# Last layer norm of the last pair tile by tile, shared by VectorE and ScalarE, with four stores

### Which function is being tuned?

```python
def _layernorm(x, axis=-1, eps=1e-05):
    m = jnp.mean(x, axis=axis, keepdims=True)
    v = jnp.var(x, axis=axis, keepdims=True)
    return (x - m) / jnp.sqrt(v + eps)

# _L0_gnn_ref: attention over columns, product with adj, bias, relu
# _L1_gnn_ref: two 256x256 kernels per batch, masked and normalised by row,
#              mixed to K; then
#   out = einsum('bnm,bmd->bnd', K, v); return einsum('bnd,ed->bne', out, W_O)
x = _layernorm(x + _L0_gnn_ref(x, wq, wk, adj, bm), axis=-1)
x = _layernorm(x + _L1_gnn_ref(x, adj, W_lang, W_grav, W_V, W_O, gate, log_sigma), axis=-1)
```

### What does the change do?

In the last step, VectorE takes the statistics, a copy and the aggregation of a tile right behind that tile's residual, and behind those of tile k the product -mean * rstd of tile k-1 (`o_shift`). GpSimd makes the sum and the power for each tile by itself. ScalarE normalises tiles 0 to 2 as o * rstd + o_shift, VectorE normalises tile 3 once these are done, and four stores of one tile each replace two stores of two tiles. The earlier pairs are as before.

```diff
-        turn_y, turn_o = sb("turn_y", [1]), sb("turn_o", [1])
+        turn_y, turn_o = sb("turn_y", [1]), sb("turn_o", [4])
+        o_shift = sb("o_shift", [4])
...
             pipeline(step)
-            store(PAIRS - 1)
-            sp.wait_ge(s["stored"], 32 * PAIRS)
+            for k in range(4):
+                sp.wait_ge(s["normed"], 2 * PAIRS - 1 + k)
+                sp.dma_start(out_v[PAIRS - 1, k // 2, :, k % 2:k % 2 + 1, :], o[:, k:k + 1, :]).then_inc(s["stored"], 16)
+            sp.wait_ge(s["stored"], 32 * PAIRS + 32)
...
             pipeline(step)
+            for k in range(3):
+                act.wait_ge(s["o_shift_done"], k + 1)
+                act.activation(o[:, k, :], o[:, k, :], ACT.Identity, bias=o_shift[:, k:k + 1],
+                               scale=o_rstd[:, k:k + 1]).then_inc(s["normed"], 1)
...
+            def o_mean_tile(pair, k):
+                dve.wait_ge(s["o_stat_done"], 4 * pair + k + 1)
+                dve.tensor_scalar(turn_o[:, k:k + 1], o_stat[:, k, 0:1], 1.0, None, ALU.mult)
+                dve.bn_aggr(o_mv[:, k, :], o_stat[:, k, :]).then_inc(s["o_mv_done"], 1)
+
+            def o_shift_tile(pair, k):
+                dve.wait_ge(s["o_rstd_done"], pair + k + 1)
+                dve.wait_ge(s["o_mv_done"], pair + k + 1)
+                dve.scalar_tensor_tensor(out=o_shift[:, k:k + 1], in0=o_mv[:, k, 0:1], scalar=-1.0,
+                                         in1=o_rstd[:, k:k + 1], op0=ALU.mult, op1=ALU.mult)\
+                    .then_inc(s["o_shift_done"], 1)
+
+            def o_norm_last(pair, k):
+                dve.wait_ge(s["o_rstd_done"], pair + k + 1)
+                dve.wait_ge(s["o_mv_done"], pair + k + 1)
+                dve.wait_ge(s["normed"], 2 * pair + k)
+                dve.tensor_scalar(o[:, k, :], o[:, k, :], o_mv[:, k, 0:1], o_rstd[:, k:k + 1],
+                                  ALU.subtract, ALU.mult).then_inc(s["normed"], 1)
...
                 for k in range(4):
                     residual(k)
+                    if not l0:
+                        o_stat_tile(p, k)
+                        o_mean_tile(p, k)
+                        if k > 0:
+                            o_shift_tile(p, k - 1)
 
             setup0()
             pipeline(step)
-            for k in range(4):
-                o_stat_tile(PAIRS - 1, k)
-            o_mean(PAIRS - 1)
-            o_norm(PAIRS - 1, 0)
-            o_norm(PAIRS - 1, 1)
+            o_norm_last(PAIRS - 1, 3)
...
             pipeline(step)
-            o_power(PAIRS - 1)
+            for k in range(4):
+                pool.wait_ge(s["o_mv_done"], PAIRS + k)
+                pool.tensor_tensor(o_var[:, k:k + 1], o_mv[:, k, 1:2], eps[:, k:k + 1], ALU.add)\
+                    .then_inc(s["o_var_done"], 1)
+                pool.wait_ge(s["o_var_done"], PAIRS + k)
+                wait(pool, s["normed"], 2 * PAIRS - 2)
+                pool.tensor_tensor(o_rstd[:, k:k + 1], o_var[:, k:k + 1], exponent[:, k:k + 1], ALU.pow)\
+                    .then_inc(s["o_rstd_done"], 1)
```

More of the change, by code:

```diff
@@ L182, in build @@
             dgr_done sg_done kl_done k_done kt_mm kt_hi_done kt_lo_done o_mm o_done o_stat_done
-            o_mv_done o_var_done o_rstd_done normed""".split()
+            o_mv_done o_var_done o_rstd_done o_shift_done normed""".split()
         s = {n: sem(n) for n in names}
@@ L882, in o_stat_tile @@
                 dve.bn_stats(o_stat[:, k, :], o[:, k, :]).then_inc(s["o_stat_done"], 1)
+            def o_mean_tile(pair, k):
[14 more added lines that the diff above has]
+                                  ALU.subtract, ALU.mult).then_inc(s["normed"], 1)
             def o_mean(pair):
                 dve.wait_ge(s["o_stat_done"], 4 * pair + 4)
-                dve.tensor_scalar(turn_o[:], o_stat[:, 3, 0:1], 1.0, None, ALU.mult)
+                dve.tensor_scalar(turn_o[:, 0:1], o_stat[:, 3, 0:1], 1.0, None, ALU.mult)
                 for k in range(4):
```

### Where does the old version spend its time?

One profiled execution on the slowest core, in us unless ns is written; L12 is line 12 of the kernel. 1 busy time (PEld: TensorE's weight loads), 2 busy tenths in 40 slices (PEclk: granted clock), 3 DMA queues, 4 the chain that ended last, 5 costly groups with the idle time before them and its releaser, 6 DMA issues.

```text
span 1056.0 us, 19673 instructions
## 1 busy us (share of the span) xinstructions
PE 1022.2 (97%) x7189; PEld 697.6 (66%) x7189; DVE 793.9 (75%) x2318; ACT 658.3 (62%) x1267; POOL 386.2 (37%) x340
## 2 busy tenths in 40 slices
PE   7988999999999999999999999999999999999995
PEld 4464848667584866758486775848677584857662
DVE  4776677868877786887778687777868777786766
ACT  2657566675766667575666757576675757666432
POOL 0334325163442516344251625425162542515200
PEclk9998999999999999999999999999999999999998
DMA  7010131413123141312314130231413023131211
GB/s 264 35 61 20 21 101 41 121 41 81 41 61 100 41 120 41 84 39 61 101 41 121 41 89 33 61 100 41 120 41 88 34 61 100 41 80 41 41 41 41
DMA packets 85233, 72.05 MB, mean 68 GB/s; under 512 B 64144, under 2 KB 64656, under 8 KB 83088
## 3 DMA queue, kind: packets, MB, share of 16 engines
q1 hardware_dynamic: 85136, 70.79, 23.0%
HBM read 21.50 MB, written 16.78 MB: 36 GB/s over the span
## 4 chain that ended last, share of the span: by engine, by line
PE 69%; DVE 9%; ACT 7%; issue 6%; POOL 1%; POOLq 0%; DVEq 0%; ACTq 0%
PE bank L254 21%; PE bank L256 21%; PE bank L255 21%; ACT t_hi L671 3%; PE bank L338 3%; ACT a_g L666 2%; DVE t_lo L1069 2%; DVE a_l L1102 2%; PE bank L261 1%; DVE h L968 1%; DVE xw_lo L910 1%; ACT att_hi L700 1%; PE bank L478 1%; DVE vb L1054 1%; DVE vb L1077 1%
## 5 line engine op out<-in xcount | busy, mean ns | idle before, releaser
L1289 POOL TENSOR_TENSOR att_lo<-att,att_hi 128x512 f16<-128x512 f32 x128 | 148.5, 1160 | 346.9 <-ACT att_hi L584 346.9
L254 PE MATMUL bank<-xw_hi,att_hi 128*128 128x257 f16 x512 | 140.4, 274 | 1.2 <-DVE wvo_lo L858 1.0
L254 PE MATMUL bank<-ht_hi,z_hi 128*128 128x256 f16 x512 | 139.6, 273 | 0.0
L255 PE MATMUL bank<-ht_lo,z_hi 128*128 128x256 f16 x512 | 139.6, 273 | 0.0
L256 PE MATMUL bank<-ht_hi,z_lo 128*128 128x256 f16 x512 | 139.6, 273 | 0.0
L256 PE MATMUL bank<-xw_hi,att_lo 128*128 128x257 f16 x512 | 139.4, 272 | 0.0
L255 PE MATMUL bank<-xw_lo,att_hi 128*128 128x257 f16 x512 | 139.1, 272 | 0.0
L1043 DVE TENSOR_TENSOR z_lo<-bank,z_hi 128x512 f16<-128x512 f32 x128 | 88.2, 689 | 48.7 <-ACT z_hi L655 48.7
L603 ACT ACTIVATE agg_t<-bank,den_inv 128x256 f32<-128x256 f32 x128 | 58.8, 473 | 80.3 <-DVE den_inv L903 79.9
L1272 POOL TENSOR_TENSOR att_lo<-h,att_hi 128x512 f16<-128x512 f32 x60 | 67.7, 1159 | 102.4 <-DVE t_lo L1069 102.4
L683 ACT ACTIVATE z_hi<-bank 128x512 f16<-128x512 f32 x64 | 37.9, 596 | 101.4 <-PE bank L256 99.5
(11 more groups left out here) (177 smaller groups left out, 2660.3 us busy)
## 6 DMA issues: line engine op xcount, KB each, us to landing
x_in<-in_x SPq DMA_DIRECT2D x16, 1024.0 KB, 5.4
x_res<-x_in SPq DMA_DIRECT2D x16, 1024.0 KB, 5.2
out_y<-o SPq DMA_DIRECT2D x32, 512.0 KB, 2.9
agg_t<-in_wl SPq DMA_DIRECT2D x4, 256.0 KB, 3.9
y<-in_wg SPq DMA_DIRECT2D x1, 1024.0 KB, 10.1
o<-in_wv SPq DMA_DIRECT2D x1, 1024.0 KB, 12.3
h<-in_woT SPq DMA_DIRECT2D x1, 1024.0 KB, 14.4
att<-in_adjT SPq DMA_DIRECT2D x1, 256.0 KB, 3.7
```

The costliest lines, as they stand in the source:

```text
L254: pe.matmul(dst, ah, bh, start=(i == 0 and first), stop=False, skip_group_check=skip)
L255: pe.matmul(dst, ah, bl, start=False, stop=False, skip_group_check=skip)
L1289: pool.tensor_tensor(att_lo[:, n[0], n[1], :], att[:, g % 2, :], att_hi[:, n[0], n[1], :], ALU.subtract).then_inc(s["att_lo_done"], 1)
```

### How long did it take before?

| | before |
|---|---|
| time, median of 3 runs | 1055.41 us |
| profiled execution, its time | 1057.68 us |
| profiled execution, its span | 1056.0 us |
| TensorE busy | 1022.2 us (97%) |
| VectorE busy | 793.9 us (75%) |
| ScalarE busy | 658.3 us (62%) |
| GpSimd busy | 386.2 us (37%) |
| mean granted clock of TensorE | 0.991 |

### What did the forecast say?

TensorE fills 97% of the span, but the change acts behind its last matmul, where VectorE limits the tiles. VectorE's earlier end (1.8 us) and the smaller last store (0.7) take 2.5 from 1055.41: about 1052.9 us, range 1052.0 to 1054.4.

### What happened to the run time?

Change in run time: -0.39%.

The changed kernel takes 1051.63 us (median of 7 runs, 1049.87 to 1052.37) against 1055.66 us for the kernel before in the same session (7 runs, 1054.95 to 1057.75). The ratio is 0.9961, with a 95% interval of 0.9951 to 0.9971: faster by 4.0 us, or 0.39%. The prediction said 2.5 us, with a range of 1052.0 to 1054.4 us that does not hold the result; it gave a chance of 0.24 to a gain of over 0.3%.

A forecast was written before the change was run, and what follows sets the result against it.

The forecast's parts named there:

- the price of the power of one column: GpSimd's power for the last tile: taken to cost what four columns cost, 1.01 us, inverse deviation near 1049.9.
- the wait of the last store behind the one ahead of it: Last store at the program's end: its queue was called nearly empty before it, and no time was counted for waiting.
- VectorE limits it: Last pair's tiles: VectorE needs 1.75 us for each, more than the 1.29 us beat of the residuals.
- The fourth tile's mean: Last tile's aggregation on VectorE: ready near 1048.5, only some 0.45 us earlier than before.
- a cheaper power: GpSimd's power for one column: making it cheaper brings little more, as ScalarE's third tile, near 1049.6, then holds up the last.
- the store's gain: Last store, 256 KB instead of 512 KB: at 380 GB/s it takes 0.7 us less.
- three normalisations taken off VectorE: End of the last pair: VectorE normalises one tile of 0.54 us instead of four, ending near 1050.5 instead of 1052.27.
- The strongest way to slower: Last pair: GpSimd slows beside busy VectorE, shifts hold up residuals by 1.5 us; near 1057 us; slower overall had chance 0.04.

### Why the direction was right and the size wrong

The main cause: the last stretch, from the start of the last pair's first residual to the end of the program, became shorter by 3.64 us (14.54 to 10.90 us in the traces), of the 4.0 us by which the medians differ. Its work now goes tile by tile: the last normalisation ends 2.41 us earlier (8.40 us after that residual instead of 10.81), and from there to the end it takes 1.23 us less (2.50 instead of 3.73). The changed kernel took 1051.63 us against 1055.66, ratio 0.9961 (0.9951 to 0.9971); the prediction had 2.5 us and a range of 1052.0 to 1054.4. Two terms of its sum failed: the price of the power of one column, and the wait of the last store behind the one ahead of it, which it put at nothing.

**Right: only the end counts, and VectorE limits it.** The prediction put the change behind TensorE's last work and expected VectorE's work on a tile (residual, statistics, copy, aggregation, shift) to exceed the 1.29 us at which products arrive. It takes 1.67 to 1.71 us for a tile, where 1.75 were estimated (the terms given for it, 0.75, 0.67 and 0.3, make 1.72). The fourth tile's mean came 6.81 us after the first residual (7.04 predicted, 7.49 before).

**Wrong: the power of one column was priced like that of four.** For GpSimd's power -0.5, which turns a variance into an inverse deviation, the prediction took 1.01 us, the price of four columns and the only one that it had read; one column takes 0.55. With four columns in the last power put back, it took 1.01 again, the last normalisation ended 0.37 us later and the stretch grew from 10.90 to 11.18 us. The prediction also said that a cheaper power would bring little more, because ScalarE's third tile would then hold up the end; by its own times that left 0.3 us (1049.6 against 1049.9). ScalarE did end level with the power (1045.01 and 1045.02), so there is little more to gain from there, but both were 0.4 us or more ahead of the forecast: with the fourth mean 0.23 us earlier, and 0.91 us from it to the inverse deviation instead of 1.4, the last normalisation ended 8.40 us after the first residual, not 9.04. This is the first 0.64 us that the sum lacked.

**Wrong: the store's gain was counted by size alone.** The prediction took 0.7 us off for 256 KB instead of 512 KB in the last store, and spoke of a queue nearly empty, but took no time off for that. From the end of the last normalisation to the end of the span it took 3.73 us before and 2.50 after, 1.23 less. With two half stores put back into the changed kernel it took 3.22: 0.72 us is the size, and 0.51 us is the wait behind the other half. Before, all of `o` became ready within 1.92 us while the data need 2.8 us, so the second half waited for the first: it landed 3.3 us after its issue, the first half after 2.8. The 3.0 us on which the prediction put the last store is the median of these two. So the wait, with 0.02 us that the size brought beyond 0.7, is the other 0.53 us. Since 0.64 and 0.53 make 1.17, the predicted 2.47 us (1.77 and 0.7, rounded to 2.5) become the 3.64 measured.

**Half right: three normalisations taken off VectorE.** The prediction counted one tile of 0.54 us on VectorE instead of four in 1.92, 1.38 us less. That is in the sum of the changed kernel, but only a small part of it is ScalarE's doing. With all four normalisations left to VectorE, tile by tile, the last one ended only 0.25 us later, since three of them ran while GpSimd was at the last sum and power. That kernel took 1051.98 us against 1055.14 (ratio 0.9965, 0.9952 to 0.9977), and its last stretch was 11.67 us. What makes the three cheap is that each tile has its own mean and power, early enough. The parts, each from one run's trace, in this order and good to about 0.1 us: the statistics alone between the residuals brought 1.4 us; means and powers by tile with four stores another 1.4; ScalarE 0.8, of which 0.5 lie behind the last normalisation, where the stores then leave at different times. Four stores alone in the kernel before brought 0.54 us, because four tiles that are ready at once still share one queue.

**The strongest way to slower didn't come.** It had GpSimd slowed beside a busy VectorE, and shifts that hold up the next residual. In the changed kernel the sums took 0.19 us and the powers 0.54 to 0.56 for each tile, and no shift waited. GpSimd was slowed only where VectorE normalised beside it: with all four normalisations on VectorE the last sum took 0.40 us and the last power 0.82, and the fourth normalisation waited for them, so that the four took 2.05 us instead of 1.92.

**What stays open.** 4.03 - 3.64 leaves 0.4 us, well within the interval (3.1 to 5.2 us). The two traces differ by another 4.1 us ahead of the first pair's first residual (145.6 and 141.5 us), where no line of the change has run. Other kernels with the new end reached this point at 142.6, 143.3 and 143.8 us, and with the old end at 143.7 and 144.1. The spans of the other executions speak against a gain there: nine of the kernel before, taken with the experiments, have a median span of 1053.4 us, and the seven of the changed kernel one of 1049.9. If each of them had the last stretch of its kernel's trace (14.54 and 10.90 us), 1038.9 and 1039.0 us lie ahead of the last pair. What made the two traces differ there was not settled; TensorE's granted clock averaged 0.91, 0.92 and 0.83 before and 1.00, 1.00 and 0.91 after in the stretches 0 to 20, 40 to 60 and 80 to 100 us, but what that cost was not worked out.

### What carries over to other kernels?

At the end of a program there is no other work to hide behind, so count what stands behind the last result of the limiting engine, item by item, the last store's size and its wait for the store ahead of it included; a median of two stores hides that wait. When a chain goes tile by tile, the work for the early tiles can fit into the waits of the last one; here a second engine for it mattered less (0.8 us of 3.6) than having the per-tile scalars early. A price read at one width is not the price at another width, and two executions' spans shouldn't be compared before the stretch that the change touches has been cut out of both.

### What did the runs show of the hardware?

- GpSimd's power of 128x1 took 0.55 us and of 128x4 1.01, the sum 0.19 and 0.20: the power goes by width, the sum hardly at all. If the power grows evenly between the two widths, a further column costs about 0.15 us (an estimate from these two figures).
- With VectorE normalising at the same time, GpSimd's sum of 128x1 took 0.40 us instead of 0.19 and its power 0.82 instead of 0.55. Beside VectorE's residuals and statistics they kept 0.19 and 0.54 to 0.56 us. The normalisations themselves were not slower: 516 to 545 ns each, against 541 to 546 with GpSimd idle in the kernel before. The Trainium skill ("Advanced Engine Details and Errata", section "VectorE Performance Modes") says that VectorE's second port to SBUF is shared with GpSimd, and that GpSimd's instructions and VectorE's two-port instructions interfere with or block each other. The trace agrees that they collide, with the loss on GpSimd's side alone; it doesn't show which mode VectorE was in.
- A store of 256 KB landed 2.0 us after its issue and one of 512 KB that met no other 2.8 us; data ran at about 380 GB/s. The Trainium skill ("DMA: Bandwidth & Descriptors", section "Anatomy of one DMA — SWDGE (gpsimd) path") gives a fixed part of about 2.0 us besides the bytes, for DMAs issued from GpSimd; no run here shows that path, as these stores are issued from SyncE. For them the two times leave a fixed part of about 1.2 us (an estimate: twice 2.0 less 2.8).
